# First attention and routing of an attention and mixture-of-experts kernel: norm of x and low one-hot rows on ScalarE, padding slots with indices of their own

**Profiler page.** The page is one execution under the profiler, slowest core; times in us unless marked ns, Lnnn a source line. Parts: engine busy times, 40 slices in busy tenths (PEclk is TensorE's granted clock), DMA queues, the critical chain, the costliest instruction groups (busy, mean ns, idle before and its releaser), DMA issues. The chain is left out here.

```text
span 1030.6 us, 18143 instructions
## 1 busy us (share of the span) xinstructions
PE 734.9 (71%) x4977; PEld 545.9 (53%) x4978; DVE 675.2 (66%) x2436; ACT 446.3 (43%) x1191; POOL 523.8 (51%) x525
## 2 busy tenths in 40 slices
PE   4988898888882752449999999774556555457676
PEld 3565665556551642338788878664454343345323
DVE  3667776775863779946556566423376888875496
ACT  2676665666652220014444444321145444554464
POOL 2454654655665200047777777750387677760002
PEclk9999898898987875559999999997875888778698
DMA  9211011010000660027777787898663233330002
GB/s 248 63 52 52 1 53 51 0 51 1 2 1 15 213 195 21 1 68 232 232 230 233 230 231 234 181 121 150 206 188 90 80 94 88 92 87 1 0 1 82
DMA packets 88025, 107.44 MB, mean 104 GB/s; under 512 B 14432, under 2 KB 77344, under 8 KB 87968
## 3 DMA queue, kind: packets, MB, share of 16 engines
q0 software_dynamic: 15360, 48.25, 19.7%
q1 hardware_dynamic: 72608, 58.50, 18.1%
HBM read 76.84 MB, written 29.88 MB: 104 GB/s over the span
## 5 line engine op out<-in xcount | busy, mean ns | idle before, releaser
L1083 POOL DMA_INDIRECT e_xg<-normed_rows,e_ids x192 | 183.9, 958 | 63.3 <-issue 52.7
L222 POOL TENSOR_TENSOR a_prob<-a_prob,a_rtot 128x1024 f32<-128x1024 f32 x64 | 121.1, 1893 | 133.8 <-DVE a_rtot L555 133.8
L1700 POOL DMA_INDIRECT c_yg<-expert_rows,slot_u x128 | 129.3, 1010 | 37.6 <-issue 37.3
L1194 DVE TENSOR_SCALAR e_y<-e_ps_y,e_weight 128x256 f32<-128x256 f32 x192 | 83.1, 479 | 81.7 <-PE e_ps_y L1158 51.8
L294 ACT ACTIVATE a_prob<-a_prob,a_ntop 128x256 f32<-128x256 f32 x256 | 126.4, 497 | 17.0 <-DVE a_ntop L551 17.0
L1147 PE MATMUL e_ps_h<-e_xgT,e_wsel 128*128 128x128 f32 x768 | 99.5, 284 | 25.1 <-DVE e_wsel L1179 16.1
L1147 PEld LDWEIGHTS e_ps_h<-e_xgT,e_wsel 128*128 128x128 f32 x768 | 92.5, 197 | 40.8 <-issue 22.9
L1114 ACT ACTIVATE e_hT<-e_ps_h 128x256 f32<-128x256 f32 x96 | 36.8, 383 | 142.8 <-PE e_ps_h L1147 142.7
L1109 ACT ACTIVATE e_xgT<-e_ps_x 128x512 f32<-128x512 f32 x96 | 52.3, 595 | 101.1 <-PE e_ps_x L1135 99.5
L547 DVE CUSTOM_DVE_ANT_0 a_prob<-a_ps_s,a_mbias 128x256 f32<-128x256 f32 x256 | 92.8, 418 | 4.4 <-PE a_ps_s L413 2.8
L1158 PE MATMUL e_ps_y<-wdown,e_hT 128*128 x384 | 93.3, 387 | 0.0
(11 more groups left out here) (291 smaller groups left out, 1438.9 us busy)
## 6 DMA issues: line engine op xcount, KB each, us to landing
expert_rows<-e_y SPq DMA_DIRECT2D x48, 512.0 KB, 3.8
wup<-in_L_ffn_W_up_dram SPq DMA_DIRECT2D x16, 512.0 KB, 5.4
wdown<-in_L_ffn_W_down_dram SPq DMA_DIRECT2D x4, 2048.0 KB, 8.5
e_xg<-normed_rows,e_ids POOLq DMA_INDIRECT x192
a_ctxb<-in_ctx_dram SPq DMA_DIRECT2D x8, 256.0 KB
normed_rows<-r_xn SPq DMA_DIRECT2D x8, 256.0 KB, 2.8
c_ctxb<-in_ctx_dram SPq DMA_DIRECT2D x2, 1024.0 KB, 7.7
c_yg<-expert_rows,slot_u POOLq DMA_INDIRECT x128, 2.8
```

Source lines behind the costliest of these rows:

```text
L222: nc.gpsimd.tensor_tensor(prob[:, i % 4], prob[:, i % 4], r, ALU.mult).then_inc(normed, 1)
L1083: nc.gpsimd.indirect_dma_start(xg[:, k, j, :], None, XN, bass.IndirectOffsetOnAxis(ap=ids[:, half, k * U + j:k * U + j + 1], axis=0)).then ...
L1194: ins = nc.vector.tensor_scalar(y[:, k % 2, 2 * p + i, :], ps_y[2 * (k % 2) + p][:, i, :], weight[:, k, 2 * p + i:2 * p + i + 1], None, AL ...
L1700: nc.gpsimd.indirect_dma_start(yg[:, k, t, j, :], None, Y, bass.IndirectOffsetOnAxis(ap=slot_u[:, b * TB + t, j:j + 1], axis=0)).then_inc( ...
```

**Starting point.**

| what | value |
|---|---|
| median of 3 runs (lowest, highest) | 1032.04 us (1028.19, 1040.06) |
| the profiled execution's own time | 1032.3 us |
| its span | 1030.6 us |
| mean granted clock | 0.849 |
| busy: PE / DVE / ACT / POOL | 734.9 / 675.2 / 446.3 / 523.8 us |
| first attention | about 0 to 329 us |
| routing, of it the one-hot build | about 329 to 447 us, 387 to 445 us |
| expert stage | about 447 to 715 us |

**Task.**

```python
x = x + xattn0(layernorm(x), ctx, ctx, mask, Wq, Wk, Wv, Wo, bo, gamma, beta)   # 16 heads of 16
#   q, k, v = queries @ Wq.T, ctx @ Wk.T, ctx @ Wv.T
#   out = relu(softmax(q k / 16) v @ Wo.T + bo) + q;  layer norm with gamma and beta
x = x + ffn0(layernorm(x), centroids, biases, Ws_up, Ws_down, W_up, W_down)     # 64 experts
#   xf = x.reshape(2048, 256); shared = silu(xf @ Ws_up) @ Ws_down
#   idx = top_k(xf @ centroids.T + biases, 8);  w = sigmoid(aff[idx]) / (sum + 1e-8)
#   routed[t] = sum over its 8 experts e of w[t, e] * silu(xf[t] @ W_up[e]) @ W_down[e]
x = x + xattn1(...)     # second attention, 4 heads, masked
x = x + ffn1(...)       # last layer, gated, with fake quantization
```

**Modification.** In the first attention, `norm_in` moves from VectorE (one operation with mean and rstd) to ScalarE (subtract, then scale; two passes of two operations), GpSimd also forms the negated mean, the copy `qtok` goes away (VectorE reads q's transpose from `ps_j`, one batch later, with q kept three batches deep), `norm_out` and `finish` move by some units, and the loops over batches are unrolled in all four engines. In `route`, six of the eight low one-hot rows of each tile are built by ScalarE as relu(1 - |count - lo|), and a padding slot s gets the index s mod 2048 in place of 0: `home` is added to all, and the product carries token minus home. Declarations of tiles and semaphores are left out below; the unrolling is shown for GpSimd and stands alike in the others.

```diff
-        qT = sb("a_qT", [P, 2, C, S])
-        qtok = sb("a_qtok", [P, TB, D])
+        qT = sb("a_qT", [P, 3, C, S])
...
             def root(b):
 
                 wait_alone(pool, ln_mv, TB * (b + 1), pool_apart)
+                if b:
+                    pool.wait_ge(xn_done, TB * b)
                 nc.gpsimd.tensor_scalar(rstd[:], mv[:, :, 1], 1e-5, None, ALU.add).then_inc(ln_var, 1)
                 pool.wait_ge(ln_var, b + 1)
                 nc.gpsimd.tensor_tensor(rstd[:], rstd[:], half[:], ALU.pow).then_inc(ln_rstd, 1)
+                nc.gpsimd.tensor_scalar(nmean[:], mv[:, :, 0], -1.0, None, ALU.mult).then_inc(nmean_done, 1)
...
                     if i == 0 and ahead >= 1:
                         mask_bias(b + 1, 1 - k)
-                    if i in (1, 3, 4) and behind >= 2:
-                        finish(b - 2, (1, 3, 4).index(i))
+                    if i in (3, 4, 5) and behind >= 2:
+                        finish(b - 2, i - 3)
                     if i == 2 and ahead >= 2:
                         root(b + 2)
-                    if i == 5 and behind >= 1:
+                    if i == 7 and behind >= 1:
                         root_out(b - 1)
...
-            with pool.Fori(1, B // 2 - 1) as b2:
-                for k in range(2):
-                    batch(2 * b2 + k, k)
+            for b in range(2, B - 2):
+                batch(b, b % 2)
...
             def q_T(b, k):
                 act.wait_ge(q_ready, b + 1)
-                nc.scalar.activation(qT[:, k], ps_j[:], ACT.Copy).then_inc(q_done, 1)
+                nc.scalar.activation(qT[:, b % 3], ps_j[:], ACT.Copy).then_inc(q_done, 1)
...
-            def q_tok(b):
-                act.wait_ge(qtok_ready, b + 1)
-                act.wait_ge(relu_done, b)
-                nc.scalar.activation(qtok[:], ps_j[:], ACT.Copy).then_inc(qtok_done, 1)
+            def norm_in(b):
+
+                act.wait_ge(nmean_done, b + 1)
+                if b:
+                    act.wait_ge(xT_ready, b)
+                for t in range(TB):
+                    ins = nc.scalar.activation(xn[:, t, :], X[:, b * TB + t, :], ACT.Identity, bias=nmean[:, t:t + 1])
+                ins.then_inc(xc_done, 1)
+                act.wait_ge(ln_rstd, b + 1)
+                act.wait_ge(xc_done, b + 1)
+                for t in range(TB):
+                    nc.scalar.activation(xn[:, t, :], xn[:, t, :], ACT.Copy, scale=rstd[:, t:t + 1]).then_inc(xn_done, 1)
...
                         out_T(b - 1)
                     if i == 4 and ahead >= 1:
                         v_out(b + 1, 1 - k)
-                    if i == 6:
-                        q_tok(b)
+                    if i == 5 and ahead >= 2:
+                        norm_in(b + 2)
                     if i == 7 and ahead >= 2:
                         x_T(b + 2)
+
+            norm_in(0)
+            for n in range(4):
+                act.wait_ge(wt_ready, n + 1)
+                src = ps_s[n // 2][:, 2 * (n % 2):2 * (n % 2) + 2, :].rearrange("p a (c q) -> p (a c) q", q=P)
+                nc.scalar.activation(wT[:, n].rearrange("p c (o q) -> p (c o) q", q=P), src, ACT.Copy).then_inc(wt_done, 1)
 
             x_T(0)
             c_T(0)
             q_T(0, 0)
             act.wait_ge(vzero, 2)
             v_out(0, 0)
+            norm_in(1)
...
-            def q_tok(b, k):
+            def q_tok(b):
                 for t in range(TB):
                     for o in range(C):
-                        ins = nc.tensor.transpose(ps_j[:, t, o * P:(o + 1) * P], qT[:, k, o, t * P:(t + 1) * P], ident[:])
+                        ins = nc.tensor.transpose(ps_j[:, t, o * P:(o + 1) * P], qT[:, b % 3, o, t * P:(t + 1) * P], ident[:])
...
                     elif i == 0 and ahead >= 1:
-                        pe.wait_ge(qtok_done, b)
+                        if b >= 2:
+                            pe.wait_ge(relu_done, b - 1)
+                        else:
+                            pe.wait_ge(v_done, 2 * (b + 1))
                         x_T(b + 1)
...
@@ -467,12 +481,12 @@
                         else:
                             pe.wait_ge(y_done, b)
                         v_tok(b + 1)
-                    if i == 7:
+                    if i == 6 and not first:
                         if ahead >= 1:
                             pe.wait_ge(v_done, 2 * (b + 2))
                         else:
                             pe.wait_ge(y_done, b)
-                        q_tok(b, k)
+                        q_tok(b - 1)
...
             pv(B - 1, 1, 3)
-            pe.wait_ge(qtok_done, B)
+            pe.wait_ge(relu_done, B - 1)
             project_out(B - 1)
+            pe.wait_ge(y_done, B)
+            q_tok(B - 1)
...
             def moments_in(b):
 
+                if b:
+                    dve.wait_ge(nmean_done, b)
                 for t in range(TB):
                     nc.vector.bn_stats(stats[:, t, :], X[:, bass.ds(b * TB + t, 1), :].rearrange("p o d -> p (o d)")).then_inc(ln_stats, 1)
                 wait_alone(dve, ln_stats, TB * (b + 1), dve_apart)
                 for t in range(TB):
                     nc.vector.bn_aggr(mv[:, t, :], stats[:, t, :]).then_inc(ln_mv, 1)
-
-            def norm_in(b, first=False):
-
-                dve.wait_ge(ln_rstd, b + 1)
-                if not first:
-                    dve.wait_ge(xT_ready, b)
-                for t in range(TB):
-                    nc.vector.tensor_scalar(xn[:, t, :], X[:, bass.ds(b * TB + t, 1), :].rearrange("p o d -> p (o d)"), mv[:, t, 0:1], rstd[:, t:t + 1],
-                                            ALU.subtract, ALU.mult).then_inc(xn_done, 1)
...
             def y_out(b):
+                if b:
+                    wait_alone(dve, yn_done, TB * b, dve_apart)
                 dve.wait_ge(proj_ready, b + 1)
                 nc.vector.tensor_tensor(y[:], ps_j[:], rows3[:, 0:1, :].broadcast_to([P, TB, D]), ALU.add).then_inc(y_done, 1)
 
             def moments_out(b):
 
                 dve.wait_ge(y_done, b + 1)
-                dve.wait_ge(qtok_done, b + 1)
-                nc.vector.scalar_tensor_tensor(out=y[:], in0=y[:], scalar=0.0, in1=qtok[:], op0=ALU.max, op1=ALU.add).then_inc(relu_done, 1)
+                dve.wait_ge(qtok_ready, b + 1)
+                nc.vector.scalar_tensor_tensor(out=y[:], in0=y[:], scalar=0.0, in1=ps_j[:], op0=ALU.max, op1=ALU.add).then_inc(relu_done, 1)
...
                         y_out(b - 1)
-                    if i == 4 and not first:
+                    if i == 1 and b >= 2:
+                        norm_out(b - 2)
+                    if i == 6 and not first:
                         moments_out(b - 1)
-                    if i == 5 and ahead >= 2:
-                        norm_in(b + 2)
-                    if i == 7 and not first:
-                        norm_out(b - 1)
...
             dve.wait_ge(s_rows, 48)
             dve.wait_ge(s_x, 16)
-            norm_in(1)
             batch(0, 0, first=True)
...
             p_T(B - 1, UNITS - 2)
             p_T(B - 1, UNITS - 1)
+            norm_out(B - 2)
             y_out(B - 1)
             moments_out(B - 1)
             norm_out(B - 1)
...
@@ route @@
+            nc.gpsimd.iota(home_i[:], pattern=[[P, ROWS]], base=0, channel_multiplier=1).then_inc(m["home_i_set"], 1)
...
             nc.scalar.activation(sig[:], aff[:], ACT.Sigmoid).then_inc(m["sig_done"], 1)
+
+            def distance(t):
+                for j in range(BY_ACT):
+                    ins = nc.scalar.activation(away[:, t % 2, j, :], count[:, 0:P], ACT.Abs, bias=nlo[:, t, j:j + 1])
+                ins.then_inc(m["away_set"], 1)
+
+            def one_hot(t):
+                if t >= 2:
+                    act.wait_ge(id_ready[t % 2], t // 2)
+                wait_alone(act, m["away_set"], t + 1, m["act_apart"])
+                nc.scalar.activation(hot_lo[:, t % 2, 0:BY_ACT, :], away[:, t % 2], ACT.Relu, bias=one[:, 0:1], scale=-1.0).then_inc(m["lo_act"], 1)
+
+            act.wait_ge(m["const_set"], 3)
+            act.wait_ge(m["iotas_f"], 3)
+            act.wait_ge(m["nlo_done"], 1)
+            distance(0)
+            for t in range(T):
+                if t + 1 < T:
+                    if t >= 1:
+                        act.wait_ge(m["lo_act"], t)
+                    distance(t + 1)
+                one_hot(t)
...
             def tile(t, k, first, last):
                 pe.wait_ge(m["lo_hot"], t + 1)
+                pe.wait_ge(m["lo_act"], t + 1)
                 pe.wait_ge(m["hi_hot"], t + 1)
...
+            dve.wait_ge(m["home_i_set"], 1)
+            nc.vector.tensor_scalar(home_i[:], home_i[:], T * P - 1, None, ALU.bitwise_and).then_inc(m["home_cut"], 1)
+            dve.wait_ge(m["home_cut"], 1)
+            nc.vector.tensor_copy(home[:], home_i[:]).then_inc(m["home_set"], 1)
...
             dve.wait_ge(m["slot_int"], 2)
+            nc.vector.tensor_scalar(own_i[:], lo_i[:], T * P - 1, None, ALU.bitwise_and).then_inc(m["own_cut"], 1)
```

(52 more changed lines are left out.)

**After the run.** New time over old: 0.9466, so faster.

| | before | after |
|---|---|---|
| median (lowest to highest, 4 runs each) | 1030.6 us (1028.19 to 1040.06) | 977.25 us (970.79 to 980.53) |
| ratio, 95% interval | 1 | 0.9466 (0.9426 to 0.9506) |
| the profiled execution's own time, span | 1032.3, 1030.6 us | 977.37, 975.3 us |
| mean granted clock | 0.849 | 0.875 |
| last residual add of the first attention ends | 328.5 us | 311.6 us |

Medians are those of all runs, while a ratio and its interval are estimated from the fast runs of both kernels (those within 1.5% of the kernel's fastest) and need not be the quotient of two medians. The stretches are differences of times in the timelines of one execution each. Of the 55 us between the two spans 29 come from the expert stage, 17 from the first attention and 9 from the one-hot stage.

What follows compares the result with a forecast made beforehand. Each stage had its own limit: padding gathers of one row at the expert stage's end, VectorE then ScalarE in the one-hot stage, TensorE in the first attention. 1032 - 22 - 12 - 8 = 990 us, range 974 to 1008.

Steps and rivals of the forecast that it cites:

- Expert stage: Expert stage's end, 655 to 715 us: padding gathers all read row 0; spread indices save 22 us.
- hot row: Expert stage's end: padding indices all at row 0 hold DMA to 136 GB/s; spread, 8.2 MB need 35 us, not 60.
- small descriptors and stores: Rival, expert stage's end: slow for 1,280 B descriptors and stores, not the row; part of a 1045 us case, slower 0.02.
- One-hot stage: Building one-hot rows: six of eight low builds leave VectorE, ScalarE sets the pace, 58 us become 45, some 12 saved.
- the start and the integer steps: One-hot stage: ScalarE's start and the extra integer steps cost 5 us on top of ScalarE's 40 us.
- First attention: First attention, led by TensorE: taking the norm of x off VectorE cuts TensorE's waits; 8 us saved.
- The feared losses: First attention: ScalarE's longer queue and TensorE's new value-copy wait give part back; at worst exponentials 2 us later in eight batches.

**Why the prediction was right, and where it was not.**

**The total.** The prediction was 990 us in a range of 974 to 1008; measured were 977.25 us, a ratio of 0.9466 (0.9426 to 0.9506). The sum was 22 us for the expert stage, 12 for the one-hot stage and 8 for the first attention, 42 us saved; the spans of the two profiles show 29 + 9 + 17 = 55. The total lies 3 us inside the lower end of the range, and it does so with some luck: two terms were 7 and 9 us too small, one 3 us too large, and the reason given for the attention's gain was a part of it at most. The main cause of the gain is the padding indices: with these alone changed the kernel took 1005.18 us, ratio 0.974, 28 of the 53 us.

**Expert stage: mechanism right, size too small.** The step was that the low rate at the end (60 us at 136 GB/s, DMA engines 0.94 busy) is a hot row, since all padding slots gather row 0, and that 22 us would come back. With the indices alone changed the stage went from 288.1 to 259.8 us, 28.3 us less. The mis-sized term is the slow stretch: it was taken to last from 655 to 715 us, while the stage ended at 734 us, and the stretch from 707 us on ran at 150 GB/s. That a rate held down by the row, and not by small descriptors and stores, was the cause is shown by two runs: with the padding slots on 2048 or on only 16 different rows, the stage took 28 us less with the same transfers. That about 160 of the 192 blocks are in use was argued in the prediction from half a block of padding for each expert, and the trace is in keeping with it: the full rate lasted from about 452 to 650 us, and 198 us at 235 GB/s are 46.5 MB, 158 blocks of 0.295 MB. Padding inside the blocks of real experts also pointed at row 0 (by the same estimate one slot in five), and there the rate was 231 to 237 GB/s in every 20 us before, and 229 to 236 after: mixed gathers did not suffer.

**One-hot stage: right engine, 9 us in place of 12.** The step was that ScalarE would set the pace at 2.5 us a tile, with 277 ns for one 128x128 operation and about 0.8 us for the 128x768 one, a guess that no row stood behind. It did set the pace, at 2.72 us a tile: the operations with a bias per partition took 388 ns each, 1.86 us for six in a row, and the wide one 919 ns. The 277 ns were those of a plain copy. Over 16 tiles that is 43.5 us in place of 40, which is the missing 3 us; the 5 us for the start and the integer steps came out. With ScalarE's rows the stage took 48.6 us, without them 57.5. One reading was wrong without changing the sum: for the six low builds that leave VectorE the prediction took off 96 x 239 ns = 23 us and left 34 us there. But builds in a row overlap, and all 128 took 22.0 us together, so that six of eight are 16.5 us and 41 us stay. Measured were 40.49 us of VectorE against 42.87 us of ScalarE in 47 us: ScalarE leads, but by little. The Trainium skill, ScalarE: Activation LUTs, section What ACT_TABLE_LOAD costs, states about 280 ns + 0.833 ns an element for an operation with such a bias, and an overlap of about 93 ns back to back; that is 387 and 920 ns, and the trace agrees with both (388 and 919 ns).

**First attention: 17 us in place of 8, and the reason given for it was a part at most.** The prediction put the gain down to the norm of x leaving VectorE. With the norm put back on VectorE in the new attention, the kernel took 1013.83 us (ratio 0.984, 0.9804 to 0.9876), against 1016.28 us (0.9821, 0.9765 to 0.9878) with it on ScalarE: the move brings the kernel nothing once the rest is there. Alone, on the attention of before with its loops unrolled, it shortened the batches from 37.3 to 34.6 us, but a later start and slower last batches left a ratio of 0.9964 (0.994 to 0.9988). What carries the gain is the rest of the new order: q's transpose is read from PSUM by VectorE one batch later, with no copy through ScalarE that TensorE waits for, and the output work stands at other units. With that rest alone a batch came every 33.8 us and the attention ended at 307.5 us, against 329.2 us with the loops unrolled and nothing else. Which of its pieces counts most was not separated. Two effects of it lighten VectorE by 3 us a batch without moving the norm: its relu with residual fell from 1761 to 678 ns (medians) when it no longer read `a_qtok` from SBUF, and the norm itself, where it stayed on VectorE, from 1358 to 406 ns for each of two, since in the new order it no longer ran beside GpSimd's multiplication. The prediction took VectorE's load for fixed by the operations on it; it hung on what GpSimd did at the time. The Trainium skill, SBUF — State Buffer, section SBUF: two separate sides, has VectorE and GpSimd share a port pair that one holds for a whole instruction, which concerns VectorE operations in a two-port mode or with two SBUF inputs (these against a GpSimd operation that reads SBUF); the trace agrees: two norms beside GpSimd's 1.89 us took 1.95 us, and 0.73 us apart from it, while the relu with one input in PSUM took 0.68 us beside it.

**What the prediction left out is TensorE's clock.** It counted waits alone. Before, a stop of 1.36 us and one of 1.66 us (the wait for the copy of q's transpose) lay just ahead of stretches in which the granted clock was down to half, 1.2 GHz, and eight transposes took 1.97 us in place of 1.04 to 1.09. After, the same place has stops of 0.32 and 1.11 us, and the clock stays at 1.00, 2.4 GHz, from 80 to 255 us (before: 0.89). Of the 4.6 us a batch became shorter, 3.0 are shorter busy time of TensorE at equal work and 1.6 are waits. That fewer stops raise the clock is how the traces of five kernels read (a batch every 37.4 us at 0.89, 37.3 at 0.91, 34.6 at 0.96, 33.8 at 0.98, 32.8 at 1.00), but a higher clock itself shortens a batch, and no run changed the clock by itself, so it is not shown. Single stops do not decide it: with the norm back on VectorE, the clock fell in one batch after stops of 0.76 and 0.23 us, and that batch took 35.8 us where its neighbours took about 33; the kernel after has stops of 1.11 and 1.19 us in every batch and kept 1.00. The Trainium skill, TensorE: Matmul & The Clock Gate, section What's actually happening, says that the full clock is released by activity; the order of the five kernels is in keeping with that.

**The feared losses.** The normalization took ScalarE 1.8 us a batch, and the batches came faster all the same. ScalarE's longer queue did cost, but at the start: TensorE waited 2.7 us for the second batch's norm and ran at 0.80 of its clock from 22 to 57 us. The first `a_oT`, the attention's first output copied by ScalarE, came at 77.4 us. In the kernel before it came at 70.3 us with a clock of 1.00 in that stretch, but in three other kernels with the same start at 71.9 to 74.8 us with a clock of 0.90, so the delay is 3 to 7 us; with the norm back on VectorE in the new attention it came at 69.5 us. TensorE's new wait for the value copy ahead of q's transpose cost its weight loads 4.7 us in six batches and its matmuls none of their larger waits. Unrolling the loops, about which the prediction had nothing, gave nothing: 1.0011 (0.9983 to 1.0039).

**What to carry to other kernels.**

Give padding slots of an indirect gather indices of their own, or a handful: gathers whose every descriptor reads one row ran at about half the rate (119 to 131 GB/s against 235), and 16 distinct rows cured it. Where TensorE leads, look at its clock beside its waits: here 3.0 of the 4.6 us gained a batch were busy time and 1.6 were waits. A copy that TensorE must wait for before it can refill a shared PSUM tile is a candidate for removal even when it takes only 0.6 us; the order without it gained 3.5 us a batch, though the copy's own share was not separated. Price an operation by the row of the same form, bias operand included; for a run of them take the busy time of the group and not the count times the mean, since they overlap. When work moves to another engine, look at the first iteration too, where nothing hides it.

**What the runs showed of the hardware.**

- Whole gathers of 128 x 1,280 B from one row of HBM: DMA engines 0.95 busy at 131 GB/s; from 16 or from 2048 different rows, in the same 45 us, 0.70 and 0.69 busy at 214 and 211 GB/s, with TensorE busy over 41 us of them. Whether the row's memory or something on the way to it is the bottleneck, no run tells.
- VectorE's f32 operations on 128x256 with all tensors in SBUF (the norm) had a median of 406 ns where they mostly ran apart from GpSimd and of 1358 ns where they ran beside it. A VectorE operation with one input in PSUM took 678 ns beside GpSimd, and with both in SBUF 1761 ns.
- The granted clock can fall to half for some 3 to 7 us in the middle of a busy stage: a mean of 0.89 from 80 to 255 us in the kernel before, with eight transposes in 1.97 us, and 1.00 with 1.04 to 1.09 us in the kernel after. One such stretch made a batch of 33 us about 2.5 us longer.
